# GpSimd's products in place in one ring of six scans, and rows of B in two buffers of their own

## The diff under test

The eight rows of SBUF are dealt out anew: six are h's (`HELD` = 6), two are B's (`b_apart`). A product is written over its h, and TensorE sums from there. So the scan of turn k waits no longer for product(k - 4) but for the sum of turn k - 6, and the product no longer for a sum. B's rows never go to yT or to the masks' buffers, so their loads no longer wait for the transposes of xn and of the masks, and each stands in SyncE's program in the turn of the scan that frees its buffer, two of GpSimd's turns earlier. The rings of `dA` and `cb` stay at four.

```diff
-        h = h_and_prod[:, 0:RING * L].rearrange("p (a l) -> p a l", a=RING)
-        prod = h_and_prod[:, RING * L:2 * RING * L].rearrange("p (a l) -> p a l", a=RING)
+        h = h_and_prod[:, 0:HELD * L].rearrange("p (a l) -> p a l", a=HELD)
+        b_apart = h_and_prod[:, HELD * L:(HELD + 2) * L].rearrange("p (a l) -> p a l", a=2)
...
-            half = of_pool[k] % 2
-            if k < masks_done:
-                return yT[:, 1, half, :]
-            return mask_sb[:, 2 * half:2 * half + 2, :, :].rearrange("p j h i -> p (j h i)")
+            return b_apart[:, of_pool[k] % 2, :]
...
                 if i >= 2:
                     sp.wait_ge(s_scan, pool_turns[i - 2] + 1)
-                if k >= masks_done:
-                    sp.wait_ge(s_mps, E - 2 + 2 * (i % 2))
                 sp.dma_start(b_buffer(k), bc_rows[b, n, :].partition_broadcast(P)).then_inc(s_bload[i % 2], 16)
...
-            if pool_turns:
-                sp.wait_ge(s_xnps, 2 * DH * LH)
-                load_b(0)
+            load_b(0)
...
-                    if k == max(pool_turns[i - 2], masks_done - 2 + 2 * (i % 2) if pool_turns[i] >= masks_done else 0):
+                    if k == pool_turns[i - 2]:
                         load_b(i)
...
                 pool.wait_ge(s_scan, k + 1)
-                if k >= RING:
-                    pool.wait_ge(s_sum, k - 3)
-                pool.tensor_tensor(prod[:, j, :], h[:, j, :], cb[:, j, :], ALU.mult).then_inc(s_prod, 1)
+                here = h[:, k % HELD, :]
+                pool.tensor_tensor(here, here, cb[:, j, :], ALU.mult).then_inc(s_prod, 1)
...
                 dve.wait_ge(s_da, k + 1)
-                if k >= RING:
-                    dve.wait_ge(s_prod, k - 3)
-                dve.tensor_tensor_scan(h[:, j, :], decays, bx, 0.0, ALU.mult, ALU.add).then_inc(s_scan, 1)
+                if k >= HELD:
+                    dve.wait_ge(s_sum, k - HELD + 1)
+                dve.tensor_tensor_scan(h[:, k % HELD, :], decays, bx, 0.0, ALU.mult, ALU.add).then_inc(s_scan, 1)
...
-            dve.wait_ge(s_sum, last - 3)
```

More of the change, by code:

```diff
@@ L22 @@
 RING = 4
+HELD = 6
 POOL_STATES = (2, 5, 8, 11, 14)
@@ L105, in selective_scan_then_routed_ternary_ffn @@
         flat = "p a l -> p (a l)"
-        before = prod[:, :, :].rearrange(flat)
+        before = h_and_prod[:, 4 * L:8 * L]
         wx_nat = before[0:96, 1024:1024 + D]
@@ L269, in selective_scan_then_routed_ternary_ffn @@
         of_dve = [k - of_pool[k] for k in range(TURNS + 1)]
-        masks_done = MASK_FROM + E
         def b_buffer(k):
-            half = of_pool[k] % 2
-            if k < masks_done:
-                return yT[:, 1, half, :]
-            return mask_sb[:, 2 * half:2 * half + 2, :, :].rearrange("p j h i -> p (j h i)")
+            return b_apart[:, of_pool[k] % 2, :]
         ROUTER_AT, CENTRE_AT, SIGNS_AT = MASK_FROM, MASK_FROM + 2, MASK_FROM + 4
@@ L333, in _ @@
             load_c(1)
-            if pool_turns:
-                sp.wait_ge(s_xnps, 2 * DH * LH)
-                load_b(0)
+            load_b(0)
             load_c(2)
             load_c(3)
-            if pool_turns:
-                load_b(1)
+            load_b(1)
             sp.wait_ge(s_zero, 1)
@@ L806, in _ @@
             dve.wait_ge(s_scan, TURNS)
-            dve.wait_ge(s_sum, last - 3)
             for c in range(LH):
                 cols = slice(c * HC, (c + 1) * HC)
-                dve.tensor_tensor(prod[:, last % RING, cols], h[:, last % RING, cols], b_ps[(last + 1) % 2][:, cols],
+                dve.tensor_tensor(h[:, last % HELD, cols], h[:, last % HELD, cols], b_ps[(last + 1) % 2][:, cols],
                                   ALU.mult).then_inc(s_last, 1)
@@ L1045, in sums @@
                         pe.wait_ge(s_last, c + 1)
-                    mm = pe.matmul(yacc[:, c * HC:(c + 1) * HC], ident, prod[:, j, c * HC:(c + 1) * HC],
+                    mm = pe.matmul(yacc[:, c * HC:(c + 1) * HC], ident, h[:, j, c * HC:(c + 1) * HC],
                                    start=first, stop=last, skip_group_check=True)
@@ L1085, in _ @@
                 if k >= LAG:
-                    sums(k - LAG, (k - LAG) % RING, first=(n == LAG), last=(n == LAG - 1))
+                    sums(k - LAG, (k - LAG) % HELD, first=(n == LAG), last=(n == LAG - 1))
                 if RING <= n < RING + LB:
@@ L1129, in turn_x1 @@
                 mm.then_inc(s_yps, 1)
-            sums(TURNS - 3, (TURNS - 3) % RING)
+            sums(TURNS - 3, (TURNS - 3) % HELD)
             pe.wait_ge(s_scan, TURNS)
@@ L1137, in _ @@
             turn_x1(3)
-            sums(TURNS - 2, (TURNS - 2) % RING)
-            sums(TURNS - 1, (TURNS - 1) % RING, last=True, apart=True)
+            sums(TURNS - 2, (TURNS - 2) % HELD)
+            sums(TURNS - 1, (TURNS - 1) % HELD, last=True, apart=True)
             for c in range(LH):
```

## The computation

```python
deltaA = jnp.exp(delta[..., None] * A)
BX = delta[..., None] * Bmat[:, :, None, :] * x[..., None]
def step(h, inp):
    dA, bx, c = inp
    h = dA * h + bx
    y = jnp.einsum('bdn,bn->bd', h, c)
    return (h, y)
...
x = x + _L0_attn_ref(_layernorm(x, axis=-1), ...)
x = x + _L0_ffn_ref(_layernorm(x, axis=-1), ...)   # softmax router, top 1 of 32 experts
```

## Baseline

| what | value |
|---|---|
| runs, us | 347.11, 344.85, 346.23; median 346.23 |
| the profiled execution | 345.58 us, of which 343.7 us are the span that the views cover |
| granted TensorE clock, mean | 0.872 |
| VectorE (DVE) busy | 297.3 us, 86% |
| GpSimd (POOL) busy | 271.7 us, 79% |
| TensorE (PE) busy | 251.1 us, 73% |
| ScalarE (ACT) busy | 159.3 us, 46% |

### One profiled run, no edit

The page is one execution under the profiler, slowest core; times in us unless marked ns, Lnnn a source line. Parts: engine busy times, 40 slices in busy tenths (PEclk is TensorE's granted clock), DMA queues, the critical chain, the costliest instruction groups (busy, mean ns, idle before and its releaser), DMA issues.

```text
span 343.7 us, 3843 instructions
## 1 busy us (share of the span) xinstructions
PE 251.1 (73%) x1183; PEld 144.1 (42%) x1184; DVE 297.3 (86%) x369; ACT 159.3 (46%) x216; POOL 271.7 (79%) x153
## 2 busy tenths in 40 slices
PE   0676498994968998979899798797970006999740
PEld 0422144441324654435565344453550003899640
DVE  1999999999999999999999997999989896656650
ACT  1375755447468565556445743333265501444210
POOL 0473988999888999999999959999937770377772
PEclk9995599997889999989999989898995555999885
DMA  7425799999998799988999773762001557898400
GB/s 243 132 75 185 251 297 300 359 376 317 315 373 273 265 331 311 301 307 296 330 314 317 259 237 106 259 219 97 2 1 52 196 212 260 286 291 270 155 2 0
DMA packets 36355, 78.80 MB, mean 229 GB/s; under 512 B 5027, under 2 KB 15789, under 8 KB 36336
## 3 DMA queue, kind: packets, MB, share of 16 engines
q1 hardware_dynamic: 23744, 63.15, 55.9%
q10 hardware_dynamic: 9776, 9.09, 8.2%
q0 software_dynamic: 2816, 6.32, 4.9%
HBM read 63.55 MB, written 17.09 MB: 235 GB/s over the span
## 4 chain that ended last, share of the span: by engine, by line
DVE 41%; PE 20%; issue 15%; DMA 9%; POOL 7%; ACT 6%; ACTq 0%; another core or an unknown queue 0%; SPq 0%; POOLq 0%; DVEq 0%
DVE xs_sb L788 16%; PE bank L1046 11%; DVE bank L783 9%; DMA xs_sb<-sorted_tokens 4%; PE bank L1011 2%; PE bank L1198 2%; POOL out_dram L457 2%; DMA x_sb<-in_L_attn_x_dram 2%; DMA out_dram<-cb,to_token 2%; POOL sorted_tokens L447 2%; ACT dA L562 2%; DVE st L817 2%; POOL xs_sb L400 1%; DVE xn L717 1%; POOL mask_sb L392 1%
## 5 line engine op out<-in xcount | busy, mean ns | idle before, releaser
L400 POOL TENSOR_TENSOR xs_sb<-xs_sb,cb 128x1024 f32<-128x1024 f32 x63 | 147.6, 2363 | 8.0 <-DVE xs_sb L788 5.3
L1046 PE MATMUL bank<-xs_sb,cst 128*128 128x512 f32 x256 | 130.8, 639 | 1.1 <-ACT xn L567 1.1
L788 DVE TENSOR_TENSOR_SCAN xs_sb<-dA,bank 128x1024 f32<-128x1024 f32 x44 | 100.6, 2286 | 1.5
L1046 PEld LDWEIGHTS bank<-xs_sb,cst 128*128 128x128 f32 x256 | 51.0, 205 | 47.5 <-issue 38.4
L783 DVE TENSOR_TENSOR bank<-bank,rows 128x1024 f32<-128x1024 f32 x44 | 53.3, 1210 | 0.1
L1011 PE MATMUL bank<-bc,pick 96*128 96x512 bf16 x88 | 30.3, 433 | 31.0 <-DVE xs_sb L788 31.0
L562 ACT ACTIVATE dA<-rows,a_neg 128x1024 f32<-128x1024 f32 x44 | 49.5, 1139 | 0.9 <-DVE rows L756 0.5
L457 POOL DMA_INDIRECT out_dram<-cb,to_token x32 | 31.8, 993 | 22.2 <-DVE cb L934 15.4
L392 POOL TENSOR_TENSOR xn<-xn,rows 128x1024 f32<-128x1024 f32 x16 | 37.6, 2352 | 5.4 <-DMA xn<-bc_rows 5.2
L788 DVE TENSOR_TENSOR_SCAN xs_sb<-bank,xn 128x1024 f32<-128x1024 f32 x16 | 36.3, 2271 | 0.3 <-ACT bank L562 0.2
L562 ACT ACTIVATE bank<-rows,a_neg 128x1024 f32<-128x1024 f32 x20 | 22.3, 1114 | 27.5 <-DVE xs_sb L788 27.5
(11 more groups left out here) (142 smaller groups left out, 335.7 us busy)
## 6 DMA issues: line engine op xcount, KB each, us to landing
cb<-bc_rows SPq DMA_DIRECT2D x63, 512.0 KB, 5.4
sorted_tokens<-wT SPq DMA_DIRECT2D x32, 257.0 KB, 10.7
xn<-bc_rows SPq DMA_DIRECT2D x16, 512.0 KB, 6.7
mask_sb<-_L_ffn_expert_masks_dram ACTq DMA_DIRECT2D x32, 256.0 KB, 5.8
xs_sb<-sorted_tokens SPq DMA_DIRECT2D x7, 1028.0 KB, 8.2
x_sb<-in_L_attn_x_dram SPq DMA_DIRECT2D x4, 512.0 KB, 7.7
mask_sb<-bc_rows SPq DMA_DIRECT2D x4, 512.0 KB, 5.7
xs_sb<-sorted_tokens SPq DMA_DIRECT2D x2, 514.0 KB, 4.3
```

Source lines behind the costliest of these rows:

```text
L400: pool.tensor_tensor(prod[:, j, :], h[:, j, :], cb[:, j, :], ALU.mult).then_inc(s_prod, 1)
L788: dve.tensor_tensor_scan(h[:, j, :], decays, bx, 0.0, ALU.mult, ALU.add).then_inc(s_scan, 1)
L1046: mm = pe.matmul(yacc[:, c * HC:(c + 1) * HC], ident, prod[:, j, c * HC:(c + 1) * HC], start=first, stop=last, skip_group_check=True)
```

## On the chip

New time over old: 0.9872, so faster.

| | before | changed kernel |
|---|---|---|
| median of 6 runs each, us | 346.02 (344.85 to 349.54) | 341.38 (341.09 to 342.54) |
| ratio of times | | 0.9872, 95% interval 0.9845 to 0.9899 |
| the profiled execution, us | 345.58 | 341.09 |
| its span, us | 343.7 | 339.3 |
| granted TensorE clock, mean | 0.872 | 0.892 |

A forecast was written before the change was run, and what follows sets the result against it. VectorE and GpSimd, nearly equal, bound the loop, with a late DMA of B stalling its last group. Gains of 3.2 us (loop) and 0.7 (shorter hold) make 3.9, giving 342.3 us against the median; range 340.8 to 344.9.

The forecast's parts named there:

- B's rows: Last group of the loop: earlier loads of B end the DMA wait, gaining 3.2 us on VectorE and 4.5 on GpSimd.
- Behind the loop: After the last scan: VectorE's tiny L825, held until GpSimd's multiply ends, lasts 0.7 us instead of 1.98; 0.7 us gained.
- Next late is ACT: Behind the loop: ACT's second L567 moves by 3.2 us to 248.0, so L476 starts at about 248.1 instead of 252.03.
- The chain from there on gives nothing back: After ACT's L476: everything is a chain without waits dated otherwise, so the 3.9 us gain should stay.
- Ring of six and product in place: In the loop: dropped waits were already over, the new wait for a sum costs nothing, in place costs the same; 0.
- The first load of B: Start of SyncE's queue: issued at 30.64, its wait for xn's transposes was over already, so dropping it gains 0.
- The loop's gain alone: Rival: L825 is long for its own reason or L430 is kept back; 2.7 to 3.2 us gained, 343.0 to 343.5; chance 0.22.
- Nothing: Rival: loads come earlier, but another thing holds GpSimd or VectorE in the last group; 346.2 us; chance 0.08.
- More: Rival: casts and GpSimd's time lie better without waits for sums, up to 1.35 us on top, 340.9; chance 0.09.
- Slower: Rival: the product in place lengthens each GpSimd product, deciding at 0.09 us each; 349.8 us at 0.15; chance 0.05.

The follow-up runs named there:

- the changed kernel's second execution: Profiled execution of the changed kernel timed once more, with nothing altered: 342.73 us; that run's median 342.17 us, ratio 0.9889 to the kernel before.
- dose: Changed kernel with one or three more GpSimd instructions ahead of the eight experts' multiply: 342.24 us (ratio 0.9906) and 347.33 us (1.0041).
- the two repeats: The changed kernel timed again, nothing altered, against the kernel before: 342.17 us (ratio 0.9889) and 342.78 us (0.9898).

## Review

### Why the prediction was right

**B's rows: as forecast.** The earlier load is the whole gain of the loop: 3.22 us on VectorE (forecast 3.2), 4.53 on GpSimd (4.5). The profiled executions of the eleven runs that issue B for turns 53 and 56 early have 36.28 to 36.34 us from scan 50 to scan 62, and the three that issue it late 39.56 to 39.75. The step's two reasons, the wait for the masks' transposes and the queue, stood side by side in the prediction; the late load in its own buffer, and the end of the masks' wait at 195.40, show that the queue set it.

**Behind the loop: right mechanism, term at the lower end.** The sum had 0.7 us from the shorter hold. Measured were 1.28 in the first execution, and 13.58 to 14.11 us for that stretch over the eight executions that issue B early and leave the multiply as it is, so 0.75 to 1.28. The hold went from 1.98 to 0.93 us, as GpSimd came 5.2 us earlier (244.03 to 238.81) and VectorE 4.1 (250.01 to 245.87). "Next late is ACT" came true in the changed kernel's second execution: there the stretch is 14.11, L815 lasts 0.61 us and ends at 249.49, and the first guess starts only at 249.99. In three of the eight ACT comes this late, and the stretch is 14.09 to 14.11, the forecast 0.7; in the other five, the first among them, it is 13.58 to 13.69. In the first execution ACT was done at 245.78, early enough that the hold was last. I had moved ACT's second L567 by the loop's 3.2 us alone; counted from the scan of turn 62 it also came 1.5 us sooner, 245.18 - 233.26 = 11.92 instead of 250.62 - 237.17 = 13.45. TensorE's sums there had run at a lower clock (0.68 from 237.5 to 240.5 us before, 1.00 from 233.8 to 235.8 after), before and then after:

```profile
237.60 2.64 PE L1046 MATMUL bank<-xs_sb,cst 128*128 128x512 f32 x4
```

```profile
233.84 1.88 PE L1036 MATMUL bank<-xs_sb,cst 128*128 128x512 f32 x4
```

**The chain from there on gives nothing back: not quite.** 0.79 us came back in this pair, 0.64 at one multiply under the low clock. Since this stretch varies from 90.9 to 93.3 us between executions, no part of it can be laid on the change.

**Ring of six and product in place: as forecast.** 0 was taken, and the two together measured 1.0005 (0.998 to 1.003). The new wait for a sum holds no scan, as argued from TensorE's order; a ring of five is enough for that, a ring of four nearly. That a product in place costs the same, argued from bx, holds: 6 ns more. GpSimd's wait of 1.36 us before the product of turn 15 is still there, now with the scan named as its end, as the prediction had argued from the scan's end at 89.74:

```profile
89.67 2.36 POOL L391 TENSOR_TENSOR xs_sb<-xs_sb,cb 128x1024 f32<-128x1024 f32 x1 [1.36 <-DVE xs_sb L779]
```

**The first load of B: a wrong step with the right result.** "Issued at 30.64 ... That wait was over already: 0" fails. I took the row of B in the earlier trace rows for the first load of B; it is the second one, for turn 5, and the two loads of C ahead of it are those for turns 2 and 3. A stretch cut a microsecond earlier would have shown the row at 29.32 and the gap of 5.7 us before it. The value, 0, holds for another reason: nobody waited for that load on VectorE's path.

**The number.** 341.38 in the first six runs is 0.9 us under the forecast, and their gain of 4.6 us just past the 3.3 to 4.5 us that carried it. The mean ratio over three batches puts it back to 3.9. That agreement is partly luck, since the three gains span 3.3 to 4.6 us.

**The rivals.** "The loop's gain alone" (343.0 to 343.5) falls, since the hold is shown by dose; the times alone would not decide it, as the two repeats gained 3.3 and 3.4 us. "Nothing" happens only where the load stays late in the queue. "More", by GpSimd's wait of 1.35 us, falls, as that wait stays. "Slower" needed 0.09 us more per product; it was 6 ns.

### What to carry to other kernels

On an in-order DMA queue, look first at what stands ahead of a late load and what each of those waits for; moving the load past them, in a buffer of its own, was worth all of the gain, and taking away its own wait without that was worth nothing. Where a tiny instruction lasts long and ends with another engine's, the time there is set by that other engine's end, so price a change by both engines' gains. Compare equal stretches cut at the same instructions before explaining a difference of a microsecond: only one stretch here was constant to 0.1 us, the others scattered by up to 2.5 us, and where that was followed TensorE's granted clock was lower in the slower execution.

### What the runs showed of the hardware

- A VectorE `tensor_scalar` on 8 numbers per partition that takes 0.17 us by itself lasted 0.61 to 6.88 us in the 13 profiled executions in which it came well before the end of GpSimd's multiply, and ended 0.02 to 0.03 us after it. In the fourteenth, the ring of four, it came 0.07 us before that end and took 0.17 us.
- At the boundary between two GpSimd instructions that follow each other directly, VectorE got in in one place and not in another: a cast issued at 68.48 ended at 69.90, 0.28 us after the first of two products; the `tensor_scalar` issued at 248.44, with a boundary at 248.8, ended at 250.01. The Trainium skill (SBUF — State Buffer, "Who interferes with whom") says that the holder keeps the ports for a whole instruction. The cast agrees; the `tensor_scalar` was held for one more of them.
- Cutting the multiply of 128x4096 into eight cost GpSimd 1 us: 8.93 us in all against 7.92 to 7.96.
- A GpSimd `tensor_tensor` of 128x1024 fp32, a subtraction with one row as both operands and output, took 1.89 us; multiplications of two rows took 2.35 to 2.37. No run tells the operation from the operands.
- A product in place cost as much as one with a place of its own (2369 and 2363 ns).
